# A causal convolution moved in part from VectorE taps to TensorE diagonal matmuls

**Profiler page.** The page is one execution under the profiler, slowest core; times in us unless marked ns, Lnnn a source line. Parts: engine busy times, 40 slices in busy tenths (PEclk is TensorE's granted clock), DMA queues, the critical chain, the costliest instruction groups (busy, mean ns, idle before and its releaser), DMA issues. The chain is left out here.

```text
span 1376.5 us, 19796 instructions
## 1 busy us (share of the span) xinstructions
PE 1149.6 (84%) x5740; PEld 872.3 (63%) x5740; DVE 1292.9 (94%) x1664; ACT 983.4 (71%) x1810; POOL 971.5 (71%) x511
## 2 busy tenths in 40 slices
PE   2927999799997989799789969799888988896875
PEld 2604665466665767587667757677667766685763
DVE  7599999989999999999999999999999999999991
ACT  1526566356564889888788878888898888886870
POOL 0204789889875577776878768787777768876884
PEclk9958999899999999999899999999999999898998
DMA  9794546666564577677677667778676767767751
GB/s 336 277 409 175 162 154 216 235 206 187 178 215 139 197 193 224 209 224 188 189 209 225 204 178 216 204 209 213 195 219 204 223 170 225 205 197 196 208 166 16
DMA packets 124490, 281.91 MB, mean 205 GB/s; under 512 B 16912, under 2 KB 66208, under 8 KB 124256
## 3 DMA queue, kind: packets, MB, share of 16 engines
q1 hardware_dynamic: 94240, 231.63, 52.6%
q0 software_dynamic: 29280, 45.88, 14.2%
q10 hardware_dynamic: 864, 3.15, 0.6%
HBM read 222.69 MB, written 61.57 MB: 207 GB/s over the span
## 5 line engine op out<-in xcount | busy, mean ns | idle before, releaser
L1054 POOL TENSOR_TENSOR scanbuf<-scanbuf,spreadbuf 128x1024 f32<-128x1024 f32 x256 | 643.1, 2517 | 239.9 <-DVE y L1136 233.5
L1146 DVE TENSOR_TENSOR_SCAN scanbuf<-scanbuf,state,y 128x512 f32<-128x512 f32 x384 | 468.3, 1258 | 0.0
L830 ACT ACTIVATE scanbuf<-region,am 128x512 f32<-128x512 f32 x512 | 340.2, 715 | 107.9 <-DVE scanbuf L1146 61.3
L1136 DVE TENSOR_TENSOR y<-region,spreadbuf 128x512 f32<-128x512 f32 x512 | 380.1, 785 | 0.0
L638 PE MATMUL y<-ident,scanbuf 128*128 128x128 f32 x2048 | 282.5, 283 | 88.1 <-POOL scanbuf L1054 87.6
L638 PEld LDWEIGHTS y<-ident,scanbuf 128*128 128x128 f32 x2048 | 243.6, 146 | 138.0 <-POOL scanbuf L1054 114.1
L597 PE MATMUL fh<-moebuf,wp 128*128 128x256 f32 x992 | 252.2, 400 | 26.9 <-ACT moebuf L842 23.9
L1065 POOL DMA_INDIRECT out<-moebuf,iy x124 | 230.0, 1855 | 59.7 <-DMA out<-xa 26.1
L597 PEld LDWEIGHTS fh<-moebuf,wp 128*128 128x128 f32 x992 | 191.5, 200 | 78.5 <-ACT moebuf L842 33.3
L1146 DVE TENSOR_TENSOR_SCAN scanbuf<-scanbuf,y 128x512 f32<-128x512 f32 x128 | 148.4, 1197 | 0.3 <-ACT scanbuf L830 0.3
L1043 POOL DMA_INDIRECT slot_inputs<-moebuf,slot x96 | 111.9, 1166 | 22.8 <-issue 22.8
(11 more groups left out here) (136 smaller groups left out, 1423.8 us busy)
## 6 DMA issues: line engine op xcount, KB each, us to landing
spreadbuf<-bc_rows SPq DMA_DIRECT2D x256, 512.0 KB, 4.7
wp<-in_packs SPq DMA_DIRECT2D x62, 514.0 KB, 5.5
moebuf<-slot_inputs SPq DMA_DIRECT2D x62, 258.0 KB, 5.2
wp<-in_packs SPq DMA_DIRECT2D x62, 257.0 KB, 4.9
slot_inputs<-gatedbuf POOLq DMA_DIRECT2D x17, 903.0 KB, 23.3
region<-in_x SPq DMA_DIRECT2D x4, 1024.0 KB, 9.5
xn_rows<-region SPq DMA_DIRECT2D x8, 512.0 KB, 5.1
xa<-in_x SPq DMA_DIRECT2D x8, 512.0 KB, 6.7
```

The costliest lines, as they stand in the source:

```text
L830: e = sa.activation(dA[q % DAR][:, i, :], delta[:, d, :], ACT.Exp, scale=am[:, at:at + 1])
L1054: gp.tensor_tensor(hC[q % 3], h[q % 3], Cb[k % 2], ALU.mult).then_inc(s_hC, 1)
L1136: dv.tensor_tensor(dBu[i][:, :], du[:, d, :], Bb[k % 2][:, i, :], ALU.mult).then_inc(s_dBu, 1)
L1146: dv.tensor_tensor_scan(h[q % 3][:, i, :], dA[q % DAR][:, i, :], dBu[i][:, :], 0.0 if first else state[:, at:at + 1], ALU.mult, ALU.add).t ...
```

**Old kernel.**

| what | value |
|---|---|
| median of three runs | 1377.06 us (1376.5 to 1378.95) |
| profiled execution | 1378.49 us, span 1376.5 us |
| VectorE (DVE) busy | 1292.9 us, 94% |
| TensorE (PE) busy | 1149.6 us, 84% |
| ScalarE (ACT) busy | 983.4 us, 71% |
| GpSimd (POOL) busy | 971.5 us, 71% |
| SCALAR_TENSOR_TENSOR of the taps, 96 | 75.7 us |

**Task.**

```python
xn = layernorm(x)                                   # (2, 2048, 256)
x_, res = split(xn @ W_in)                          # 512 channels each
x_pad = pad(x_, 3 zeros ahead in time)
x_conv = depthwise_conv(x_pad, conv_w)[:, :L] + conv_b   # 4 taps, one filter per channel
u = silu(x_conv)
delta, Bm, Cm = split(u @ W_x)                      # 64, 16, 16
delta = softplus(delta @ W_dt + b_dt)
state_t = exp(delta_t * A) * state_(t-1) + delta_t * B_t * u_t   # for 512 channels x 16 states
y = (sum over states of state_t * C_t + u * D) * silu(res)
out = x + y @ W_out + moe(xn)
```

**Patch.** For chunks 3 to 7, tiles 2 and 3 are convolved on TensorE. ScalarE makes four diagonal matrices per tile (the identity scaled by the tap's weight of each channel) in a single buffer `cdiag`; TensorE accumulates four matmuls over shifted views of `xr` in the bank `po`; ScalarE evicts the sum with the bias to `U`. The evictions of the projection for these tiles only write `xr`. VectorE's taps of tiles 0 and 1, and all taps of chunks 0 to 2, stay. The copy of the halo moves from step 16 to step 18 of the chunk.

```diff
--- before.py
+++ after.py
@@ -99,6 +99,7 @@
         am = sb("am", [P, ND * N])
         dsk = sb("dsk", [P, ND])
         dskip = sb("dskip", [P, ND, P])
+        cdiag = sb("cdiag", [P, TAPS, P])
         b2 = sb("b2", [E + 1, DM])
 
         region = sb("region", [P, TT * DM])
@@ -219,6 +220,7 @@
         s_sf = sem("side_bank_filled")
         s_sv = sem("side_bank_vacated")
         s_tap = sem("conv_tap_added")
+        s_cd = sem("conv_diagonals_made")
         s_halo = sem("halo_kept")
         s_u = sem("u_ready")
         s_bcd = sem("bc_rows_stored")
@@ -265,6 +267,13 @@
         LEAD = 3
 
 
+        CONV = 3
+
+        def taps_before(c):
+
+            return (min(c, CONV) * ND + max(c - CONV, 0) * 2) * HALO
+
+
 
         side = [("inx", 0, j) for j in range(ND)] + [("xp", 0), ("dt", 0, 0), ("dt", 0, 1)]
         for c in range(NC):
@@ -272,7 +281,9 @@
             side += [("dt", c, 3)] + [("back", c - 1, 3)] * (c > 0)
             side += [("out", c - 1, 0), ("out", c - 1, 1)] * (c > 0)
             side += [("inx", c + 1, j) for j in range(ND)] * (c < NC - 1)
-            side += [("ct", c), ("res", c, 0), ("res", c, 1), ("res", c, 2), ("res", c, 3), ("back", c, 0)]
+            side += [("ct", c), ("res", c, 0), ("res", c, 1)]
+            side += [("conv", c + 1, 2), ("conv", c + 1, 3)] * (CONV <= c + 1 < NC)
+            side += [("res", c, 2), ("res", c, 3), ("back", c, 0)]
             side += [("xp", c + 1), ("dt", c + 1, 0)] * (c < NC - 1) + [("back", c, 1)]
             side += [("dt", c + 1, 1)] * (c < NC - 1)
         side += [("back", NC - 1, 2), ("back", NC - 1, 3), ("out", NC - 1, 0), ("out", NC - 1, 1)]
@@ -529,6 +540,15 @@
                 for m in range(KM):
                     mm = pe.matmul(po[:, :], win[:, m, j * P:(j + 1) * P], xnT[c % 2][:, m, :],
                                    start=(m == 0), stop=(m == KM - 1))
+                mm.then_inc(s_sf, 1)
+
+            def convolve(c, j):
+
+                enter("conv", c, j)
+                pe.wait_ge(s_halo, c + 1)
+                pe.wait_ge(s_cd, (c - CONV) * 2 + j - 1)
+                for k in range(TAPS):
+                    mm = pe.matmul(po[:, :], cdiag[:, k, :], xr[:, j, k:k + TC], start=(k == 0), stop=(k == TAPS - 1))
                 mm.then_inc(s_sf, 1)
 
             def gate_project(c, i):
@@ -687,6 +707,8 @@
                     out_project(c - 1, (r - 4) // 2, r % 2)
                 elif r in (8, 9, 10, 11) and c + 1 < NC:
                     in_project(c + 1, r - 8)
+                elif r in (15, 16) and CONV <= c + 1 < NC:
+                    convolve(c + 1, r - 13)
                 elif r == 12:
                     turn_weights(c)
                 elif r == 13:
@@ -756,15 +778,33 @@
                 if c < 2:
                     sa.wait_ge(s_xrs[c], 32)
                     sa.wait_ge(s_T, 2 * c + 2)
-                sa.activation(xr[:, j, HALO:], po[:, :], ACT.Copy)
+                copied = sa.activation(xr[:, j, HALO:], po[:, :], ACT.Copy)
+                if c >= CONV and j >= 2:
+                    copied.then_inc(s_sv, 1)
+                    return
 
                 at_least(sa, s_ns, 32 * (c - 2) + 18)
                 at_least(sa, s_du, (c - 1) * ND)
                 sa.activation(U[c % 2][:, j, :], po[:, :], ACT.Identity, scale=cw[:, j, HALO:TAPS],
                               bias=cb[:, j:j + 1]).then_inc(s_sv, 1)
 
+            def diagonals(c, j):
+
+                if c > CONV or j == 3:
+                    sa.wait_ge(s_sf, after("conv", c if j == 3 else c - 1, 2 if j == 3 else 3))
+                for k in range(TAPS):
+                    e = sa.activation(cdiag[:, k, :], ident[:, :], ACT.Copy, scale=cw[:, j, k:k + 1])
+                e.then_inc(s_cd, 1)
+
+            def take_conv(c, j):
+                sa.wait_ge(s_sf, after("conv", c, j))
+                sa.activation(U[c % 2][:, j, :], po[:, :], ACT.Identity, bias=cb[:, j:j + 1]).then_inc(s_sv, 1)
+
             def silu_u(c, j):
-                sa.wait_ge(s_tap, c * ND * HALO + (5, 6, 11, 12)[j])
+                if c >= CONV and j >= 2:
+                    sa.wait_ge(s_sv, after("conv", c, j))
+                else:
+                    sa.wait_ge(s_tap, taps_before(c) + (5, 6, 11, 12)[j])
                 sa.activation(U[c % 2][:, j, :], U[c % 2][:, j, :], ACT.Silu).then_inc(s_u, 1)
 
             def silu_gate(c, i):
@@ -928,6 +968,14 @@
                 unit = scatter_at(s + 1)
                 if unit is not None and unit[3] == 0:
                     number_rows(*unit[:3])
+                if CONV <= c + 1 < NC:
+                    if r == 12:
+                        diagonals(c + 1, 2)
+                    elif r == 15:
+                        take_conv(c + 1, 2)
+                        diagonals(c + 1, 3)
+                    elif r == 16:
+                        take_conv(c + 1, 3)
                 sc, step = shared_at(s)
                 if step == 1:
                     for f in range(ND):
@@ -1147,7 +1195,7 @@
                                       0.0 if first else state[:, at:at + 1], ALU.mult, ALU.add).then_inc(s_h, 1)
 
             def tap(c, j, k):
-                done = c * ND * HALO + j // 2 * 2 * HALO + 2 * k + j % 2
+                done = taps_before(c) + j // 2 * 2 * HALO + 2 * k + j % 2
                 if k == 0:
                     dv.wait_ge(s_sv, after("inx", c, j))
                     dv.wait_ge(s_halo, c + 1)
@@ -1157,7 +1205,9 @@
                                         in1=U[c % 2][:, j, :], op0=ALU.mult, op1=ALU.add).then_inc(s_tap, 1)
 
             def keep_halo(c):
-                dv.wait_ge(s_tap, (c + 1) * ND * HALO)
+                dv.wait_ge(s_tap, taps_before(c + 1))
+                if c >= CONV:
+                    dv.wait_ge(s_sf, after("conv", c, 3))
                 if (c + 1) % CPB:
                     dv.tensor_copy(xr[:, :, 0:HALO], xr[:, :, TC:TC + HALO]).then_inc(s_halo, 1)
                 else:
@@ -1406,10 +1456,10 @@
                     if r in (10, 11, 12):
                         tap(c + 1, 0, r - 10)
                         tap(c + 1, 1, r - 10)
-                    elif r in (13, 14, 15):
+                    elif r in (13, 14, 15) and c + 1 < CONV:
                         tap(c + 1, 2, r - 13)
                         tap(c + 1, 3, r - 13)
-                    elif r == 16 and c + 2 < NC:
+                    elif r == 18 and c + 2 < NC:
                         keep_halo(c + 1)
                     elif r == 25:
                         rounding(c + 1, 0)
```

**After the run.** Run time went up by 1.6%.

| | before | after |
|---|---|---|
| median | 1378.01 us (4 runs, 1376.5 to 1379.13) | 1399.62 us (4 runs, 1397.55 to 1402.56) |
| profiled span | 1376.5 us | 1398.3 us |
| VectorE busy | 1292.9 us | 1274.3 us |
| TensorE busy | 1149.6 us | 1177.2 us |
| ScalarE busy | 983.4 us | 995.3 us |

The changed kernel is slower: the ratio is 1.0159, with a 95% interval of 1.0136 to 1.0182. VectorE did lose work, 18.6 us of busy time, and the span still grew by 21.8 us.

A forecast was written before the change was run, and what follows sets the result against it. The prediction took VectorE to set the pace in the scan loop: 1377 us, less 20.7 us of removed taps, plus 7.5 us of new waiting, gave 1364 us, with a range of 1354 to 1377 us.

The forecast's parts named there:

- the credit for the removed taps: Tiles 2 and 3, five of eight chunks: 30 VectorE taps of 0.69 us removed, 20.7 us off the end.
- VectorE sets the pace, so its removed work comes off the end: Scan loop: VectorE, busy 98% from 750 to 1050 us, sets the end, so all 20.7 us removed count.
- The convolutions cost TensorE 4.8 us per chunk: Per chunk, TensorE gains eight 512-column matmuls of about 0.6 us each, about 4.8 us.
- The diagonals cost ScalarE at most 4 us per chunk: Per chunk, ScalarE gains eight scaled 128x128 copies, at most 4 us since a 128x256 one takes 504 ns.
- Both engines have the room on average, so their work costs nothing: Scan loop: TensorE and ScalarE each have about 20 us free in 150, room on average for the added work.
- The chain of convolve, evict, rebuild and convolve costs 1.5 us of waiting per chunk, 7.5 us in all: Between ScalarE's two SiLU blocks: 1.5 us of new VectorE waiting in each of five chunks, 7.5 us.
- The two decays 1.9 us apart: Said to be in chunk 5: decays of successive steps start 1.9 us apart, so ScalarE was already catching up.
- ScalarE's lead: Around the two convolutions: ScalarE was put some 10 us ahead of VectorE.
- The strongest way to the other side: TensorE and ScalarE held back one step per chunk, scans wait for decays, 6 to 7 us lost five times: 1390 us; slower: 0.11.

**Why the prediction was wrong.**

The main cause of the slower time is where the new work stands. The two convolutions hold TensorE for 3.6 to 5.8 us each in steps 15 and 16 of five chunks, directly ahead of the sums that VectorE's gates of steps 16 and 17 wait for. Before the change these sums were ready only 0.2 to 3.7 us ahead of the gates. With the taps left out and TensorE's convolutions alone put at these steps the kernel took 1391.5 us; with the same matmuls at steps 26 and 28 it took 1370.3 us; with none it took 1367.6 us. So 21 us hang on the place (16 us in the traces), and the amount of work costs 3 us.

The step of the prediction that failed is that the work added to TensorE and ScalarE costs nothing, as both have the room on average: it cost 23 us. The second failure is the credit for the removed taps, 20.7 us forecast and 11 us measured.

The whole account, in medians: leaving out the taps brings 11 us (1378.6 to 1367.6 us); the work added on TensorE and ScalarE takes 23 us back (1390.8 us, in a kernel in which neither engine waits for the other's part); the two engines' waiting for each other takes 9 us more (1399.6 us). The traces, without the start of the kernel, give 7, 20 and 11 us.

Point by point:

- *VectorE sets the pace, so its removed work comes off the end.* This step failed by half. The forecast credited 30 taps of 0.69 us, 20.7 us, to the path. Leaving out these taps, with nothing in their place, brought 11 us. VectorE's busy time fell by 15.1 us and not by 20.7, as its other instructions became longer. And VectorE was 98% busy in the scan loop, but TensorE was close behind it, with sums ready 0.2 to 3.7 us before the gates. When VectorE came earlier, its waits before gates and expert products rose from 13.7 to 21.6 us.
- *The convolutions cost TensorE 4.8 us per chunk.* This term was mis-sized. The forecast counted eight matmuls of 0.6 us. The records show eight for each tile, two per float32 matmul, and the two convolutions of a chunk took 7.2 to 9.4 us (5.11 and 3.60 us in chunk 3). The group of the input projection had the same factor, as its 128 records stand for 64 matmuls of the program. The Trainium skill, FP8 and Floating Point Precision, section "TensorE Precision Notes", says that a true FP32 product takes 4 passes through the array; four passes of 512 columns at 2.4 GHz are an estimate of 0.85 us, and the trace agrees with 3.60 us for four, 0.90 us each.
- *The diagonals cost ScalarE at most 4 us per chunk.* The size was right: four took 1.26 us, about 2.5 us per chunk. That it lay off the path was wrong. ScalarE's added diagonals and evictions alone, with TensorE left as it was, took the kernel without the taps from 1367.6 to 1382.8 us. They stand ahead of ScalarE's work on the expert rows, which TensorE needs before it comes to the sums; the trace shows longer waits for it in chunks 4 and 6, but not enough of them for the whole 15 us, so how the rest arises stays open.
- *Both engines have the room on average, so their work costs nothing.* This is the step that turned the sign. The room was there and was of no use. TensorE had about 20 us free in 150 us, but with the taps left out it was busy for 22.79 of 22.80 us around the gates of chunk 3. The usable room is elsewhere in the chunk: the same matmuls cost 3 us at steps 26 and 28 and 24 us at steps 15 and 16.
- *The chain of convolve, evict, rebuild and convolve costs 1.5 us of waiting per chunk, 7.5 us in all.* VectorE's waits for TensorE grew by 43.6 us, 8.7 us per chunk and not 1.5. The part that vanishes when the engines do not wait for each other is 9 us of the time (11 us in the traces) and so near the forecast, in part by luck: the forecast did not say that TensorE waits for ScalarE's copy of the expert rows, which stands behind the convolution (2.42 us in chunk 3). The rest is the delay of the sums by the added work, which this term did not hold. The two decays 1.9 us apart, on which the estimate of ScalarE's lead rests, are in chunk 4 by the program's numbers and not in chunk 5.
- *The strongest way to the other side: scans wait for decays, 1390 us.* The direction and the rough size were right, the mechanism was not. Between 450 and 1380 us no scan waited for a decay. The waits were at the gates and the expert products, for TensorE.

Two other causes were tried and are small. With the diagonals made once the kernel took 1396.8 us, and with the first gate one step later it took 1399.7 us, no gain (their traces are 7 and 4 us shorter). With three of the four taps left out of each convolution it took 1391.0 us. The matmuls were shorter there, but TensorE's wait for ScalarE stayed at 2.42 us in chunk 3, as ScalarE starts its part when the convolution ends. The costs of TensorE's work (24 us) and of ScalarE's (15 us) do not add to the 23 us of both. Either one alone makes VectorE wait longer at the same gates: those of step 16 in chunks 3 and 6 waited 2.9 and 2.1 us without the added work, 5.4 and 6.4 us with TensorE's, 3.6 and 4.4 us with ScalarE's. That the two delays hide behind each other is argued from this and not shown. How the 9 us of mutual waiting divide over the order inside ScalarE's step stays open. With ScalarE's part moved behind its other work the kernel took 1395.3 us, with an interval that holds both a gain of 9 us and none; its one trace, of the fastest of four executions, is 14 us shorter. A useful convolution in the late steps was not tried, as the projection of x needs its result in step 20.

**What to carry to other kernels.**

When work is moved off the busiest engine, price both sides at the steps where they stand: the freed engine gains only until it meets the next engine's result, and the new work comes back as time if it stands in the loaded engine's in-order program ahead of something that the first engine waits for. Look in the timeline for how long before its use that result is ready (here 0.2 to 3.7 us) and compare it with the length of the new work (here 3.6 to 5.8 us); the average busy share does not tell it. To find whether amount or place costs the time, put the same work, with nobody reading it, at another step.

**What the runs showed of the hardware.**

The same convolution of eight records took 5.11 us after TensorE had stood idle for 3.27 us and made one sum, and 3.60 us some 10 us later. The granted clock (PEclk) was 0.51 from 655 to 658 us and 1.00 from 664 us on, where 1.00 is 2.4 GHz and 0.50 is 1.2 GHz:

```profile
core 0: us, PE busy (x) PEld busy (x) DVE busy (x) ACT busy (x) POOL busy (x), PEclk, DMA share, GB/s
655.00:658.00 3.00, 3.00 (x5) 1.26 (x5) 2.29 (x2) 0.00 (x0) 3.00 (x3) 0.51 0.75 271
653.00:660.00 7.00, 6.18 (x16) 3.01 (x16) 4.29 (x4) 0.83 (x2) 6.83 (x4) 0.76 0.61 225
664.00:670.00 6.00, 6.00 (x26) 3.82 (x25) 4.32 (x6) 1.18 (x2) 2.35 (x1) 1.00 0.33 96
```

The low clock does not explain the slower time: over the whole execution the granted clock was 0.945 before the change and 0.951 after it, and the same part of chunk 3 has it in both kernels. Before the change it met the sum at 658.31 us, after an idle time of 4.68 us, and the expert matmuls behind it, which took 3.62 us, against 1.89 us for as many of them 9 us later:

```profile
660.07 3.62 PE L597 MATMUL fh<-moebuf,wp 128*128 128x256 f32 x8
669.05 1.89 PE L597 MATMUL fh<-moebuf,wp 128*128 128x256 f32 x8
```

```profile
660.00:662.00 2.00, 2.00 (x7) 1.64 (x6) 2.00 (x1) 0.01 (x1) 2.00 (x2) 0.50 0.94 242
```

So in these stretches the work that came soon after a wait took 1.5 to 1.7 us more than the same work did later, be it a convolution or expert matmuls.
